# A cross-attention layer: layer inputs and encoder states turned by DMA transposes in place of TensorE

## The chip, the cores and the metric

The kernel runs on 1 core of a Trainium2 chip. The metric is the device time of one execution in microseconds (us). Five engines run their own instruction streams and meet at semaphores: PE (TensorE, matrix products and transposes, results in PSUM), ACT (ScalarE), DVE (VectorE), POOL (GpSimd), and SP, which here only issues DMAs, in order.

## The reference

One decoder layer, on 32 sequences of 128 tokens of width 512, 16 heads of 32:

```
ln  = layernorm(x, ln1);  q, k, v = split(ln @ w_qkv + b_qkv)
x   = x + attention(q, k, v, mask_self) @ w_ao + b_ao
ln  = layernorm(x, ln2);  q = ln @ w_q + b_q;  k, v = split(ctx @ w_kv + b_kv)
x   = x + attention(q, k, v, mask_cross) @ w_co + b_co
ln  = layernorm(x, ln3);  return x + gelu(ln @ w1 + b1) @ w2 + b2
attention: scores = q k^T / sqrt(32), scores * mask - 10000 * (1 - mask), softmax, times v
```

The inputs are float32: `x` and `ctx` (the encoder states) of 32 x 128 x 512, masks of 128 x 128.

## The kernel before, in words

**Precision.** The projections multiply float32 numbers as pairs of fp16 numbers: a value is split into a high half (the cast to fp16, made by ACT) and a low half (the value less its high half, made by DVE), and three products are added: low x high, high x low, high x high (`PASSES`). Weights are split once. Scores, softmax and probabilities times values are float32.

**Tiling.** A group `g` is two sequences (`b` = 0, 1). Groups 0 to 15 are the self layer, 16 to 31 the cross layer (`crosses(g)`), and 32 and 33 are the first two blocks of input of the MLP, whose norm and turning are done at the end of attention (`leads(g)`). Each group has 8 slots `n`, one for each sequence and each quarter of the heads. Every engine has a function `slot(g, n, cur, prev, nxt)` which lists by hand, in order, what the engine does in that slot, for the group before, this one and the next; `run` calls it, with two hardware loops of one group each for the steady groups.

**PE's order** in a group, as far as it matters: slot 0, output rows of sequence 0 of the group before (`outputs`); slot 1, values of sequence 0 (`values`, 12 matmuls of 512 columns); slot 2, first half of the values of sequence 1, four `weigh_values` of the group before (probabilities times values), second half of the values; slot 3, output rows of sequence 1 of the group before, scores of sequence 1 of this group; slots 4 to 7, keys and queries of the next group (`keys`, `queries`, one column block a slot), then its scores of sequence 0. A transpose of probabilities (`transpose_probs`) ends each slot.

**Turning.** Keys, queries and values contract over the width, so x (normed, in `xn`, tokens on partitions) and in the cross layer the encoder states (`enc_t`) must be turned: width on partitions. Before, PE does that in `flip_x` and `flip_enc`: four transposes of 128x128 float32 (L657) into the PSUM bank `ps_c`; ACT casts the bank to the high half (`high_flip`, L800 and L802) in `xT` or `encT`; DVE subtracts for the low half (`low_flip`, L916 and L918). The function `flips` says in which slot. In a self group both x flips stand in slot 2: one ahead of the second half of the values, one at the end of the slot. In a cross group x of sequence 0 is turned in slot 0, x of sequence 1 and the encoder states of sequence 0 in slot 2, the encoder states of sequence 1 in slot 3. `ps_c` also takes keys and values of sequence 0, so each flip waits until the bank has been read. The bank `ps_q` takes queries, values of sequence 1 and output rows.

**Other work.** DVE per slot scales the scores by the mask (L882), adds the mask and takes the maximum (L892), inverts the softmax sums (L901), and besides does the output rows (L909), the low half of the context (L918 on `a_cT`), layer norm of the group after next, and a look at (or a split of) a weight or encoder piece for later stages (L1113). ACT does the exponentials (L770), copies of probabilities (L761), values (L793), keys and queries (L784) and the high half of the context (L824). POOL normalises the probabilities (L1280). SP loads x, encoder states, masks, residual rows and pieces of weights, and stores rows of y; where a DMA overwrites a buffer, SP waits for its readers, and everything behind it in SP's order waits too.

Of the kernel before, what the change touches and what calls it, by code (L numbers as in the profile page):

```python
# [14 lines left out]
P = 128  # L15
# [46 lines left out]
def xattn_layer(nc, a, out):  # L62
# [22 lines left out]
    with ExitStack() as top:  # L85
# [115 lines left out]
        def mlp_split(k):  # L201
            return SPLIT_MLP + k + 1
# [16 lines left out]
        def load_norm(sp, st):  # L219

            for i, vec in enumerate(norms[st]):
# [8 lines left out]
        names = ("sc_done pt_done pv_done k_done q_done v_done o_done xT_done encT_done cT_done exp_done pT_copied "  # L230
                 "k_copied q_copied v_copied xTh_done encTh_done cTh_done scaled mask_begun masked  inverted normal "
                 "xTl_done encTl_done cTl_done stats_done aggr_done "
# [3 lines left out]
        def attention(st):  # L236
# [11 lines left out]
            m_add = buf("m_add", [P, GB, P])  # L248
            xT = buf("xT", [P, 2, KC, GB * P], F16)
# [49 lines left out]
            def flips(g, n, nxt, last):  # L299

                if not nxt:
                    inside = {(gN - 1, 4): (gN, 0), (gN - 1, 5): (gN, 1), (gN, 0): (gN + 1, 0), (gN, 1): (gN + 1, 1)}
# [3 lines left out]
                if opens(g + 1):  # L306
                    return [("enc" if last else "x", g + 1, n - 2)] if n in (2, 3) else []
# [107 lines left out]
            with nc.Block() as block:  # L415
                @block.sync
                def _(sp):
# [11 lines left out]
                    def load_enc(g, b):  # L429
                        if known(g, NG + 1):  # L430
                            sp.wait_ge(s["encT_done"], at((g - NG) * GB - GB + b + 1))
                        sp.dma_start(enc_t[:, b], a["ctx"][row(g, b)]).then_inc(enc_in[b], 16)

# [38 lines left out]
                    def slot(g, n, cur, prev, nxt):  # L472
# [46 lines left out]
                        pass_piece(g, n)  # L519
# [20 lines left out]
                def _(pe):  # L540
# [81 lines left out]
                    def values(g, b, half):  # L622
                        if half == 0:
                            if b == 0:
                                pe.wait_ge(s["k_copied"], at((g + 1) * KC))
                                if crosses(g) and not (isinstance(g, int) and g == gN - 1):
                                    pe.wait_ge(s["xTl_done"], at((g + 1) * GB + 1))
# [32 lines left out]
                    def flip_x(g, b):  # L660
                        pe.wait_ge(s["xn_done"], at(g * GB + b + 1))
                        if opens(g - 1) and (b == 1 or not crosses(g)):
                            pe.wait_ge(row_ready, 1 + crosses(g - 1))
                        if b == 1 and opens(g) and crosses(g):
                            pe.wait_ge(s["encTl_done"], 1)
                        elif b == 1:
                            pe.wait_ge(s["xTl_done"], at(g * GB + b))
                        elif leads(g) and g > gN:
                            pe.wait_ge(s["xTl_done"], g * GB)
                        elif leads(g) or known(g, 1) and not crosses(g - 1):  # L670
                            pe.wait_ge(s["v_copied"], at((g - 1) * GB + 1))
                        elif known(g, 1):
                            pe.wait_ge(s["k_copied"], at(g * KC))
                        if b == 1 and known(g, 1) and crosses(g - 1) and not leads(g):
                            pe.wait_ge(s["v_copied"], at((g - 1) * GB + 1))
                        flip(xn, b, "xT_done")

                    def flip_enc(g, b):
                        pe.wait_ge(enc_in[b], at(16 * (g - NG + 1)))
                        if opens(g):  # L680
                            pe.wait_ge(s["xTl_done"], g * GB + b + 1)
                        elif b == 0:
                            pe.wait_ge(s["xTl_done"], at(g * GB + GB))
                        else:
                            pe.wait_ge(s["encTl_done"], at((g - NG) * GB + b))
                        flip(enc_t, b, "encT_done")

                    def slot(g, n, cur, prev, nxt):
# [11 lines left out]
                        for what, k, b in flips(g, n, nxt, False):  # L700
                            (flip_x if what == "x" else flip_enc)(k, b)
# [12 lines left out]
                        for what, k, b in flips(g, n, nxt, True):  # L714
                            (flip_x if what == "x" else flip_enc)(k, b)
# [40 lines left out]
                def _(act):  # L756
# [38 lines left out]
                    def high_flip(dst_t, done, count, free, high, by=None):  # L795
                        act.wait_ge(s[done], at(count))
                        for name, value in free:
                            act.wait_ge(s[name], at(value))
                        if by is None:
                            nc.scalar.copy(dst_t, ps_c[:]).then_inc(s[high], 1)  # L800
                        else:
                            nc.scalar.activation(dst_t, ps_c[:], ACT.Copy, scale=by).then_inc(s[high], 1)  # L802

                    def flip_x(g, b):

                        free = [("q_done", g * KC)] if known(g, 1) else []
                        if leads(g):
                            free = [("sc_done", gN * GB)]
                        elif known(g, 1) and not crosses(g - 1):
                            free.append(("v_done", (g - 1) * GB + b + 1))  # L810
                        high_flip(x_cols(g, HI, b), "xT_done", g * GB + b + 1, free, "xTh_done")

# [1115 lines left out]
```

## Time and profile before

| | us |
|---|---|
| median of 3 runs (1701.03 to 1702.62) | 1701.32 |
| profiled execution, its own time | 1702.81 |
| its span, first to last instruction | 1700.9 |
| a steady self group (299.79 to 330.03 of the span) | 30.24 |
| a steady cross group (702.31 to 733.23) | 30.92 |
| first MLP product starts at | 1048.03 |
| busy in the span: PE 97%, DVE 72%, ACT 64%, POOL 42% | |

Durations in the rows below come from the profiled execution. In a timeline each row has the start, the duration, the engine and line, the operation with its output and inputs, and the number of instructions merged in the row; in brackets, how long the engine was idle ahead of it, and for whom. Matrix products are pipelined, so that rows of PE overlap.

### The profile page before, as it was taken

What the parts mean: (1) busy time and instruction counts of PE and PEld (TensorE: products, weight loads), DVE (VectorE), ACT (ScalarE), POOL (GpSimd) and SP (SyncE); (2) the same over time, 40 slices, a digit from 0 to 9 for tenths busy, and PEclk for the clock granted to TensorE, in tenths of its full rate; (3) what the DMA queues carried; (4) which work ended last, traced back from release to release, by engine and by line L of the source; (5) the groups of instructions that cost most, each with busy time, mean ns of one, the idle gap of its engine ahead of it and who ended that gap; (6) DMA issues with size and microseconds to landing.
All of it is one profiled execution on the core that took longest, in us unless ns stands there. A gap on an engine that the chain in (4) does not pass through costs nothing. (4 is left out here: it accounts for less than half of the span.)

```text
span 1700.9 us, 43083 instructions
## 1 busy us (share of the span) xinstructions
PE 1645.3 (97%) x14350; PEld 1135.4 (67%) x14350; DVE 1216.6 (72%) x3904; ACT 1091.5 (64%) x3259; POOL 708.2 (42%) x852
## 2 busy tenths in 40 slices
PE   3899999999999999999999997999999999999999
PEld 2567777677776776777777764456666666666665
DVE  6878878777776777888878775796656565666553
ACT  2678778788887787888888975553434344343433
POOL 0356656556565565565565662450212212020210
PEclk9899999999999999999999999999999999999999
DMA  5232223223232233333332312421101010201010
GB/s 164 85 119 91 89 87 96 93 88 96 83 104 69 67 111 110 102 102 105 102 115 98 109 61 95 127 111 53 51 26 58 20 56 19 64 13 63 1 50 26
DMA packets 85393, 135.11 MB, mean 79 GB/s; under 512 B 14208, under 2 KB 22400, under 8 KB 85248
## 3 DMA queue, kind: packets, MB, share of 16 engines
q1 hardware_dynamic: 83136, 129.04, 23.7%
q10 hardware_dynamic: 2112, 4.19, 0.7%
q8 instruction: 84, 1.38, 0.3%
q14 instruction: 61, 0.50, 0.1%
HBM read 108.02 MB, written 25.17 MB: 78 GB/s over the span
## 5 line engine op out<-in xcount | busy, mean ns | idle before, releaser
L1280 POOL TENSOR_TENSOR a_p_s<-a_p_s,a_rcp 128x512 f32<-128x512 f32 x256 | 266.6, 1042 | 404.9 <-DVE a_rcp L901 404.6
L770 ACT ACTIVATE a_p_s<-a_t_s,a_mx 128x128 f32<-128x128 f32 x1024 | 400.2, 398 | 8.3 <-DVE a_mx L892 8.3
L1565 PE MATMUL m_ps_y<-w,m_g_r 128*128 128x512 f16 x1536 | 345.0, 379 | 0.0
L892 DVE CUSTOM_DVE_ANT_0 a_t_s<-a_ps_s,a_m_add 128x128 f32<-128x128 f32 x1024 | 237.1, 288 | 49.8 <-DVE a_ps_s L882 49.4
L1565 PEld LDWEIGHTS m_ps_y<-w,m_g_r 128*128 128x128 f16 x1536 | 150.4, 98 | 167.0 <-issue 0.7
L1623 ACT ACTIVATE m_g_t<-parts,bias_cols,back 128x512 f32<-128x512 f32 x112 | 90.8, 811 | 240.1 <-DVE parts L1735 240.1
L770 ACT ACTIVATION_READ_ACCUMULATOR a_p_s<-a_t_s,a_mx 128x1 f32 x1024 | 198.8, 194 | 0.0
L1711 DVE SCALAR_TENSOR_TENSOR m_g_r<-m_g_t,up_by,m_g_r 128x512 f16<-128x512 f32 x128 | 110.6, 865 | 116.2 <-ACT m_g_r L1634 116.1
L582 PE MATMUL a_ps_q<-a_xT,w 128*128 128x256 f16 x1536 | 190.9, 275 | 0.0
L761 ACT COPY a_pT<-a_ps_t 128x512 f32<-128x512 f32 x256 | 149.2, 583 | 64.2 <-PE a_ps_t L561 63.8
L882 DVE TENSOR_TENSOR a_ps_s<-a_ps_s,a_m_mul 128x512 f32<-128x512 f32 x256 | 174.3, 681 | 17.7 <-PE a_ps_s L552 17.7
L593 PE MATMUL a_ps_q<-w,a_cT 128*128 128x512 f16 x768 | 181.7, 379 | 2.5 <-DVE a_cT L918 2.1
L582 PEld LDWEIGHTS a_ps_q<-a_xT,w 128*128 128x128 f16 x1536 | 148.5, 99 | 24.4 <-issue 6.1
L561 PE MATMUL a_ps_t<-ident,a_p_s 128*128 128x128 f32 x1024 | 155.9, 275 | 6.9 <-POOL a_p_s L1280 6.5
L561 PEld LDWEIGHTS a_ps_t<-ident,a_p_s 128*128 128x128 f32 x1024 | 123.0, 142 | 39.5 <-POOL a_p_s L1280 18.4
L1835 POOL TENSOR_TENSOR m_rstd<-m_mv,eps_t 128x1 f32<-128x1 f32 x28 | 5.4, 191 | 336.1 <-DVE m_mv L1757 336.1
L593 PEld LDWEIGHTS a_ps_q<-w,a_cT 128*128 128x128 f16 x768 | 71.3, 98 | 76.9 <-DVE a_cT L918 2.6
L582 PE MATMUL a_ps_c<-a_xT,w 128*128 128x256 f16 x768 | 97.0, 277 | 6.7 <-DVE w L1213 4.8
L784 ACT ACTIVATE qk<-a_ps_q,bias_cols,back 128x256 f32<-128x256 f32 x128 | 72.3, 564 | 43.7 <-PE a_ps_q L582 43.0
L1634 ACT ACTIVATE m_g_r<-m_g_t,up_by 128x512 f16<-128x512 f32 x128 | 92.6, 723 | 11.7
L582 PE MATMUL a_ps_c<-a_encT,w 128*128 128x256 f16 x768 | 94.4, 273 | 1.0 <-issue 0.6
L1515 PE MATMUL m_ps_h<-m_xo_odd,w 128*128 128x256 f16 x768 | 89.1, 273 | 0.0
(151 smaller groups left out, 2954.6 us busy)
## 6 DMA issues: line engine op xcount, KB each, us to landing
w_stage<-in_w SPq DMA_DIRECT2D x64, 256.0 KB, 3.3
a_x_t<-in_x SPq DMA_DIRECT2D x32, 256.0 KB, 2.6
a_res_t<-in_x SPq DMA_DIRECT2D x32, 256.0 KB, 3.1
x_after_self<-a_y_t SPq DMA_DIRECT2D x32, 256.0 KB, 2.1
w_stage<-in_ctx SPq DMA_DIRECT2D x32, 256.0 KB, 3.1
a_x_t<-x_after_self SPq DMA_DIRECT2D x32, 256.0 KB, 2.6
a_enc_t<-in_ctx SPq DMA_DIRECT2D x32, 256.0 KB, 3.4
a_res_t<-x_after_self SPq DMA_DIRECT2D x32, 256.0 KB, 2.9
```

The lines of the kernel that those rows point to most:

```text
L561: last = nc.tensor.transpose(ps_t[:, j], p_s[:, n % 2, j], ident[:])
L582: last = nc.tensor.matmul((ps_c if unit == WK else ps_q)[:, 0:GB], weights(g, hw)[:, unit, kc, c * P:(c + 1) * P], xt[:, hx, kc], start=(k ...
L593: last = nc.tensor.matmul(bank, lhs(hx, kc), weights(g, hw)[:, unit, kc], start=(k == 0), stop=(k == len(steps) - 1))
L761: nc.scalar.copy(pT[:, n % KC], ps_t[:]).then_inc(s["pT_copied"], 1)
L770: last = nc.scalar.activation(p_s[:, n % 2, j], t_s[:, n % 2, j], ACT.Exp, scale=-1.0, bias=mx[:, n % 2, j:j + 1], accum_out=sums[:, n % 2 ...
L882: nc.vector.tensor_tensor(ps_s[:, :, c], ps_s[:, :, c], m_mul[:, b].unsqueeze(1).to_broadcast([P, HQ, P]), ALU.mult).then_inc(s["scaled"], 1)
L892: last = nc.vector.tensor_tensor_reduce(out=t_s[:, n % 2, j], in0=ps_s[:, j, c], in1=m_add[:, b], scale=-1.0, scalar=LEAST, op0=ALU.add, o ...
L1280: nc.gpsimd.tensor_tensor(p_s[:, n % 2], p_s[:, n % 2], rcp[:, n % 2].unsqueeze(2).to_broadcast([P, HQ, P]), ALU.mult).then_inc(s["normal" ...
L1565: last = nc.tensor.matmul(ps_y[b][:], g_r[:, k % 4, hg, b * P:(b + 1) * P], w2[hw][:, j // KC, j % KC], start=(k == 0 and x == 0), stop=(k ...
L1623: nc.scalar.activation(g_t[:, k % 2], src, ACT.Gelu_apprx_tanh, bias=bias_cols[:, UP, j:j + 1], scale=back[:, UP, 0:1]).then_inc(m["gelu_d ...
L1634: nc.scalar.activation(g_r[:, k % 4, HI], g_t[:, k % 2], ACT.Copy, scale=up_by[:, SG:SG + 1]).then_inc(m["gh_done"], 1)
L1711: nc.vector.scalar_tensor_tensor(out=g_r[:, k % 4, LO], in0=g_t[:, k % 2], scalar=up_by[:, SG:SG + 1], in1=g_r[:, k % 4, HI], op0=ALU.mult ...
```

## The change

PE no longer turns layer inputs or encoder states in attention. ACT and DVE split `xn` and `enc_t` as they lie, tokens on partitions, into two new fp16 buffers `x_s` and `enc_s` (high and low half side by side). SP then issues DMA transposes, one for each half, from there into `xT`, `encT` or the MLP's `mlp_xT`, each of which stays a single buffer for each sequence: a transpose may start when the splits are done and the last reader of the group before has read (queries, or values where those read the buffer). The keys wait for the transposes of both sequences. The slots of the splits (`splits`) and of the issues (`turns`) are new; the encoder states are loaded a group earlier (slot 3 of the group two ahead). The hardware loops stay loops of one group.

```diff
+            x_s = buf("x_s", [P, GB, 2, H], F16)
+            enc_s = buf("enc_s", [P, GB, 2, H], F16)
...
-            def flips(g, n, nxt, last):
+            def splits(g, n, nxt, last):
...
+                if isinstance(g, int) and g < 0:
+                    return [("x", g + 1, int(last))] if n == 2 else []
                 if not crosses(g + 1):
-                    return [("x", g + 1, int(last))] if n == 2 else []
...
+                    first = 1 if isinstance(g, int) and g == 0 else 0
+                    return [("x", g + 1, n - first)] if n in (first, first + 1) and last else []
                 if last:
-                    return [("enc", g + 1, 0)] if n == 2 else []
-                return {0: [("x", g + 1, 0)], 2: [("x", g + 1, 1)], 3: [("enc", g + 1, 1)]}.get(n, [])
+                    return {0: [("enc", g + 1, 0)], 1: [("x", g + 1, 1)]}.get(n, [])
+                return {0: [("x", g + 1, 0)], 2: [("enc", g + 1, 1)]}.get(n, [])
+
+            def turns(g, n, nxt):
...
+                if not crosses(g + 1):
+                    return [("x", g + 1, n - 2)] if n in (2, 3) else []
+                return {1: [("x", g + 1, 0)], 2: [("enc", g + 1, 0), ("x", g + 1, 1)],
+                        3: [("enc", g + 1, 1)]}.get(n, [])
...
+                    def turn_x(g, b):
+
+                        if leads(g):
+                            sp.wait_ge(s["sc_done"], gN * GB)
+                        elif known(g, 1) and not crosses(g - 1):
+                            sp.wait_ge(s["v_done"], at((g - 1) * GB + b + 1))
+                            sp.sem_inc(s["split_seen"], 1)
+                        elif known(g, 1):
+                            sp.wait_ge(s["q_done"], at(g * KC))
+                            sp.sem_inc(s["split_seen"], 1)
+                        sp.wait_ge(s["xl_done"], at(g * GB + b + 1))
+                        sp.sem_inc(s["split_seen"], 1)
+                        for h in (HI, LO):
+                            sp.dma_start_transpose(x_cols(g, h, b), x_s[:, b, h]).then_inc(x_turned[b], 16)
+
+                    def turn_enc(g, b):
+
+                        if known(g, NG + 1):
+                            sp.wait_ge(s["v_done"], at((g - 1) * GB + b + 1))
+                            sp.sem_inc(s["split_seen"], 1)
+                        sp.wait_ge(s["encl_done"], at((g - NG) * GB + b + 1))
+                        sp.sem_inc(s["split_seen"], 1)
+                        for h in (HI, LO):
+                            sp.dma_start_transpose(encT[:, h, :, b * P:(b + 1) * P], enc_s[:, b, h]
+                                                   ).then_inc(enc_turned[b], 16)
...
-                        if n == 0 and cur and nxt and crosses(g + 1):
-                            load_enc(g + 1, 0)
-                            load_enc(g + 1, 1)
+                        if n == 3 and cur and nxt and crosses(g + 2) and not (isinstance(g, int) and g + 2 >= gN):
+                            load_enc(g + 2, 0)
+                            load_enc(g + 2, 1)
+                        if not (isinstance(g, int) and g <= 0) and nxt and n == 3:
+                            for what, k, b in turns(g, n, nxt):
+                                (turn_x if what == "x" else turn_enc)(k, b)
                         if n == 3 and cur and nxt:
                             load_mask(g + 1, 0)
                             load_mask(g + 1, 1)
                         if n in (2, 5) and prev:
                             store(g - 1, n // 5)
+                        if not (isinstance(g, int) and g <= 0) and nxt and n != 3:
+                            for what, k, b in turns(g, n, nxt):
+                                (turn_x if what == "x" else turn_enc)(k, b)
...
                     def keys(g, c):
                         if c == 0:
-                            pe.wait_ge(s["xTl_done"], at((g + 1) * GB))
-                            if crosses(g):
-                                pe.wait_ge(s["encTl_done"], at((g - NG + 1) * GB))
+                            for b in range(GB):
+                                pe.wait_ge(x_turned[b], at((g + 1) * 32))
+                                if crosses(g):
+                                    pe.wait_ge(enc_turned[b], at((g - NG + 1) * 32))
+                            if known(g, 1):
+                                pe.wait_ge(s["v_copied"], at((g - 1) * GB + 1))
...
-                    def flip(src, b, done):
-                        for kc in range(KC):
-                            last = nc.tensor.transpose(ps_c[:, kc], src[:, b, kc * P:(kc + 1) * P], ident[:])
-                        last.then_inc(s[done], 1)
...
+                    def split_x(g, b):
+
+                        act.wait_ge(s["xn_done"], at(g * GB + b + 1))
+                        if known(g, 1):
+                            act.wait_ge(x_turned[b], at(g * 32))
+                        nc.scalar.copy(x_s[:, b, HI], xn[:, b]).then_inc(s["xh_done"], 1)
...
+                    def split_x(g, b):
+                        dve.wait_ge(s["xh_done"], at(g * GB + b + 1))
+                        nc.vector.tensor_tensor(x_s[:, b, LO], xn[:, b], x_s[:, b, HI], ALU.subtract
+                                                ).then_inc(s["xl_done"], 1)
...
+                        if k == 0:
+                            for b in range(GB):
+                                pe.wait_ge(x_turned[b], 32 * (2 * NG + MB // GB))
```

The encoder's splits are the same with the scale of the encoder states (`up_by`). The slots of the last two groups and of the start (`splits` and `turns` with `nxt` false or `g` below 0) follow the same pattern.

## Rows read from the trace of the kernel before

**Rows 1.** Stretches, one steady group each: engines' busy us (instructions), clock, DMA share, GB/s.
```profile
299.79:330.03 30.24, 30.22 (x315) 21.85 (x313) 24.18 (x101) 24.09 (x86) 17.94 (x23) 1.00 0.28 91
...
702.31:733.23 30.92, 30.92 (x322) 22.74 (x321) 25.54 (x103) 25.24 (x88) 17.96 (x22) 1.00 0.33 106
```
**Rows 2.** Timeline of PE, a self group, slots 2 to 4.
```profile
305.22 0.66 PE L657 MATMUL a_ps_c<-ident,a_xn 128*128 128x128 f32 x4
305.71 1.46 PE L593 MATMUL a_ps_q<-w,a_xT 128*128 128x512 f16 x6
...
307.50 0.63 PE L657 MATMUL a_ps_c<-ident,a_xn 128*128 128x128 f32 x4
307.97 2.75 PE L593 MATMUL a_ps_q<-w,a_cT 128*128 128x512 f16 x12
310.74 0.66 PE L561 MATMUL a_ps_t<-ident,a_p_s 128*128 128x128 f32 x4
...
312.44 1.48 PE L582 MATMUL a_ps_c<-a_xT,w 128*128 128x256 f16 x12
```
**Rows 3.** Timeline of PE, the last attention group, which has no flip there.
```profile
1017.70 1.47 PE L593 MATMUL a_ps_q<-w,a_encT 128*128 128x512 f16 x6
...
1019.93 2.75 PE L593 MATMUL a_ps_q<-w,a_cT 128*128 128x512 f16 x12 [0.33 <-ACT a_v_t L793]
1022.52 0.60 PE L561 MATMUL a_ps_t<-ident,a_p_s 128*128 128x128 f32 x4
1023.05 1.17 PE L552 MATMUL a_ps_s<-qk 32*128 32x128 f32 x32
```
**Rows 4.** Timeline of PE, a cross group, slots 0 to 4.
```profile
700.14 0.60 PE L657 MATMUL a_ps_c<-ident,a_xn 128*128 128x128 f32 x4
700.58 1.46 PE L593 MATMUL a_ps_q<-w,a_cT 128*128 128x512 f16 x6
...
704.90 0.60 PE L561 MATMUL a_ps_t<-ident,a_p_s 128*128 128x128 f32 x4
...
708.23 1.46 PE L593 MATMUL a_ps_q<-w,a_encT 128*128 128x512 f16 x6
...
714.10 1.17 PE L552 MATMUL a_ps_s<-qk 32*128 32x128 f32 x32
715.20 1.48 PE L582 MATMUL a_ps_c<-a_encT,w 128*128 128x256 f16 x12
```
**Rows 5.** Timeline of DVE, the same cross group: its low halves.
```profile
701.47 0.69 DVE L916 TENSOR_TENSOR a_xT<-a_ps_c,a_xT 128x512 f16<-128x512 f32 x1 [0.58 <-ACT a_xT L800]
...
708.58 0.69 DVE L918 SCALAR_TENSOR_TENSOR a_cT<-a_ps_o,a_cT 128x512 f16<-128x512 f32 x1 [0.50 <-ACT a_cT L824]
...
711.40 0.75 DVE L918 SCALAR_TENSOR_TENSOR a_encT<-a_ps_c,up_by,a_encT 128x512 f16<-128x512 f32 x1 [1.53 <-ACT a_encT L802]
```
**Rows 6.** Timeline of SP's queue (issue times); then the page's issues, us to landing.
```profile
17.27 0.51 SPq L214 DMA_DIRECT2D bias_cols<-in_b_q  x1
17.81 2.09 SPq L214 DMA_DIRECT2D bias_cols<-in_b_kv  x1
...
716.52 0.36 SPq L451 DMA_DIRECT2D x_after_cross<-a_y_t  x1
...
727.05 0.86 SPq L432 DMA_DIRECT2D a_enc_t<-in_ctx  x2
...
x_after_self<-a_y_t SPq DMA_DIRECT2D x32, 256.0 KB, 2.1
...
bias_cols<-in_b_q SPq DMA_DIRECT2D x1, 2.0 KB, 6.2
```
**Rows 7.** Timelines of DVE and PE at the start, before the first group.
```profile
18.68 0.69 DVE L916 TENSOR_TENSOR a_xT<-a_ps_c,a_xT 128x512 f16<-128x512 f32 x1 [2.64 <-ACT a_xT L800]
21.26 0.69 DVE L916 TENSOR_TENSOR a_xT<-a_ps_c,a_xT 128x512 f16<-128x512 f32 x1 [1.89 <-ACT a_xT L800]
...
30.56 2.72 PE L582 MATMUL a_ps_c<-a_xT,w 128*128 128x256 f16 x12 [4.79 <-DVE w L1213]
```

More of the change, by code:

```diff
@@ L229, in xattn_layer @@
         stored = [sem(f"stored{b}") for b in range(GB)]
[L230 to L232 removed]
+        x_turned = [sem(f"x_turned{b}") for b in range(GB)]
+        enc_turned = [sem(f"enc_turned{b}") for b in range(GB)]
+        names = ("sc_done pt_done pv_done k_done q_done v_done o_done cT_done exp_done pT_copied "
+                 "k_copied q_copied v_copied xh_done ench_done cTh_done scaled mask_begun masked  inverted normal "
+                 "split_seen xl_done encl_done cTl_done stats_done aggr_done "
                  "rstd_done spread_out stats_seen xn_done centred eps_added y_done mask_ready res_ready")
@@ L518, in slot @@
                             load_params(sp, UP)
-                        pass_piece(g, n)
+                        if isinstance(g, int) and g <= 0 or not nxt:
+                            pass_piece(g, n)
+                            for what, k, b in turns(g, n, nxt):
+                                (turn_x if what == "x" else turn_enc)(k, b)
+                        else:
+                            pass_piece(g, n)
                         if (g, n) == (0, 0):
@@ L793, in copy_values, with split_enc @@
                         nc.scalar.copy(v_t[:, b], ps_v[b]).then_inc(s["v_copied"], 1)
[L795 to L811, printed above, removed]
-                    def flip_enc(g, b):
-                        free = [("k_done", g * KC), ("v_done", (g - 1) * GB + b + 1)] if known(g, NG + 1) else []
+                    def split_x(g, b):
[3 more added lines that the diff above has]
+                        nc.scalar.copy(x_s[:, b, HI], xn[:, b]).then_inc(s["xh_done"], 1)
+                    def split_enc(g, b):
+                        act.wait_ge(enc_in[b], at(16 * (g - NG + 1)))
+                        if known(g, NG + 1):
+                            act.wait_ge(enc_turned[b], at((g - NG) * 32))
                         if opens(g):
                             act.wait_ge(scales_ready, W_CROSS)
-                        high_flip(encT[:, HI, :, b * P:(b + 1) * P], "encT_done", (g - NG) * GB + b + 1, free,
-                                  "encTh_done", up_by[:, ENC:ENC + 1])
+                        nc.scalar.activation(enc_s[:, b, HI], enc_t[:, b], ACT.Copy, scale=up_by[:, ENC:ENC + 1]
+                                             ).then_inc(s["ench_done"], 1)
                     def high_context(g, b):
@@ L838, in slot @@
                             split_weights(g, n)
-                        for what, k, b in flips(g, n, nxt, False):
-                            (flip_x if what == "x" else flip_enc)(k, b)
+                        for what, k, b in splits(g, n, nxt, False):
+                            (split_x if what == "x" else split_enc)(k, b)
                         if n in (1, 2) and cur:
@@ L846, in slot @@
                             split_weights(g, n)
-                        for what, k, b in flips(g, n, nxt, True):
-                            (flip_x if what == "x" else flip_enc)(k, b)
+                        for what, k, b in splits(g, n, nxt, True):
+                            (split_x if what == "x" else split_enc)(k, b)
                         if not (cur or prev) and n >= 4:
@@ L987, in slot @@
                             low_context(g, 0)
-                        for what, k, b in flips(g, n, nxt, False):
-                            (flip_x if what == "x" else flip_enc)(k, b)
+                        for what, k, b in splits(g, n, nxt, False):
+                            (split_x if what == "x" else split_enc)(k, b)
                         if cur or prev or n < 4:
@@ L993, in slot @@
                             invert_sums(0, 1)
-                        for what, k, b in flips(g, n, nxt, True):
-                            (flip_x if what == "x" else flip_enc)(k, b)
+                        for what, k, b in splits(g, n, nxt, True):
+                            (split_x if what == "x" else split_enc)(k, b)
                         if not (cur or prev) and n >= 4:
```

70 lines of the change are left out of this document (19 added, 51 removed).

## The prediction, made before the changed kernel ran

> **What bounds the kernel now.** I read the page's busy table first, then the table by stretches, then the timeline of TensorE (PE) through one group of each attention layer, and only then the timelines of ScalarE (ACT), VectorE (DVE) and the DMA queue (SP) beside it. The reader is to see in [rows 1] that PE is busy through all of a self group of 30.24 us and a cross group of 30.92 us, at a granted clock of 1.00 (the 2.4 GHz level), while DVE and ACT have 5 to 6 us to spare in each. So attention is paced by what PE is given to do; the MLP behind it is not touched by the change. A PE instruction's true cost is the step from its start to the next one's start, since the printed durations overlap.
>
> **The change part by part.** The sum is made against the profiled execution, 1702.81 us (1.9 us around the span of 1700.9), 0.09% above the median of 1701.32.
>
> *Flips that leave PE, self layer.* Two flips (four 128x128 transposes each) stand in every steady group. The first steps on by 305.71-305.22 = 0.49 us, the second by 307.97-307.50 = 0.47 [rows 2]. The second is no gain: the output rows of the group before, which come next, write the bank that ACT's copy of the values must have emptied. The last attention group shows this, as it has no flip there: PE waits 0.33 us for that copy, and from the second half of the values to the output rows it takes 1019.93-1017.70 = 2.23 us [rows 3], against 307.97-305.71 = 2.26 with the flip. Behind the output rows the self group loses 2.77-2.59 = 0.18 us to the next transposes (307.97 to 310.74, against 1019.93 to 1022.52), because DVE comes late out of the two low halves. In the new order those stand in slots 0 and 1, where ACT has idle time, so I let the 0.18 go. Gain: 0.49+0.03+0.18 = 0.70 us; the first keys start at 311.74 in place of 312.44.
>
> *Cross layer.* Four flips. The first costs 700.58-700.14 = 0.44 [rows 4], the second 0.49 as in the self group; a third, behind the values, again only covers the copy, and a fourth stands inside the output rows. The second half of the values would start at 708.23-0.93 = 707.30, and the copy lets the output rows go 2.23 later, at 709.53. DVE's low half of the context is a second gate. It started at 708.58 [rows 5]; a split of 0.69 now comes ahead of it in slot 1 and the wait of 0.50 for ACT goes, with some 0.1 for ACT's extra cast: it ends near 709.55, so the output rows start at 709.65. With 2.59 for them, 0.53 to the scores [rows 3] and 1.10 to the keys (714.10 to 715.20), the keys come at 713.87 in place of 715.20: 1.33 us. ACT's casts and DVE's subtracts themselves are moved, not added (an x split reads SBUF in place of PSUM); they stay inside the spare 5 us.
>
> *The wait that is added.* The keys of slot 4 now wait for DMA transposes. For the self layer the last pair may start when the values of slot 2 are done (305.22+1.46 = 306.7), and the keys want it at 311.74: 5.0 us. For the cross layer the last pair is the encoder's second half. It needs its low half, which DVE now makes in slot 2 behind the context: 709.5 plus 0.7 is 710.2. On SP the loads of the next encoder states stand ahead of it, 0.43 each [rows 6], the second of them waiting for the same low half: the pair starts at 710.7 at the earliest, 3.2 us before the keys want it.
>
> *What a transposing DMA costs* is not in this trace. A plain one holds SP for 0.36 us, a bias column (512 separate pieces) for 0.51, and for 2.09 when the queue is full. Landing after the issue is 2.1-0.36 = 1.75 us for a store that reads SBUF, and 6.2-0.51 = 5.7 for a bias column [rows 6]. I take 1.2 us of SP for each transpose, the middle, since the source is cut into many pieces as a column is, but the queue is not full in a steady group (DMA share about 0.3 in [rows 1]); and 1.75 for the landing, from the store, which is nearest as it reads SBUF through the same queue. A pair then takes 2x1.2+1.75 = 4.15 us from its first issue.
>
> Self: 306.8+4.15 = 310.95, before 311.74, no stall. Cross, along SP: x half 0 from 701.5 (its low half, [rows 5]) to 703.9; the store of y to 704.25; encoder half 0 from 704.5 (values of half 0 done, 704.90-0.44) to 706.9; x half 1 to 709.35; the weight or look piece to 709.7; first encoder load to 710.1; second from 710.3 to 710.65; encoder half 1 from 710.75 to 713.15; landed 714.9, keys at 715.0. That is 1.1 late, and 0.2 ahead of 715.20. What stands behind these on SP (masks, residuals, later pieces) lands a slot or more before it is used, so nobody on the path waits; DVE's look in slot 3 may wait up to 1 us, covered as DVE then only reaches the next scale at about the time the scores are ready. Without that cover it would add the 1 us to a group.
>
> *Ends.* At the start DVE waited 2.64 and 1.89 us ahead of its two low halves, as flip, cast and subtract took turns in one bank [rows 7]. The second wait goes, and of the first at least the 0.49 of a flip: 2.4 us, by which the weight split that releases the first keys at 30.56 is earlier. The four transposes, ready for SP at about 18.5, are in at 18.5+4.8+1.75 = 25, under that. In the drain four flips go from a chain that mostly waits for softmax, 1 us.
>
> Sum: 15 self transitions x 0.70 = 10.5; 16 cross x 0.2 = 3.2; 2.4; 1.0: 17.1 us. 1702.81-17.1 = 1685.7, and on the median's level **1684 us**.
>
> **Rivals.**
> *Cheap transposes.* SP is held for a plain 0.43 and nothing is late: cross gains its whole 1.33, 21.3 in place of 3.2, in all 35.2: 1666 us. For it: a plain DMA of 256 KB, as much as a pair moves, lands in 2.1. Against it: no DMA of the trace reorders elements but the columns, and they are dear. The Trainium skill (page "DMA: Bandwidth & Descriptors", section "Latency and other measured facts") gives DMA transposes 261 GB/s; by an estimate from that, a pair's 256 KB is about 1.0 us of data, which is this rival.
>
> *SP becomes the bound of the cross groups (the other side).* Eight transposes are issued in a row there, so their price counts eight times. At 2.09 each the same walk goes: x half 0 to 705.7, store 706.05, encoder half 0 to 710.25, x half 1 to 714.4, piece and two loads to 715.6, the last pair to 719.8, keys at 721.6: 6.4 us late x 16 = 102; self keys at 312.75, 0.3 x 15 = 5; less 3 for the ends: 1805 us. A landing of 5.7 with 1.2 of issue gives cross 718.95 (+3.75 x 16) and self 314.9 (+2.45 x 15), 1795 us. It decides from about 1.4 us a transpose (there cross is 0.9 later than before, which eats the self layer's gain and the ends'), or a landing of some 2.7. For it: one queue, in order, behind waits. Against: the 0.36 rows. The Trainium skill (page "VectorE: DVE Perf Modes", section "The three transpose paths") puts a 128x128 2-byte block at 1309 ns by DMA and 390 on TensorE. The trace has 0.11 to 0.12 us a block on TensorE (0.44 to 0.49 for four, in four-byte elements), so for that path the measurement decides and not the page; if the DMA's blocks went one by one, an estimate from the page is 5.2 us a DMA and 42 us for the eight of a cross group, longer than the group, and a time near 1980.
>
> *The PE time goes, but the chain through DVE takes its place.* DVE is busy 24.2 of 30.24, and its masks gate the scores; if the split in slot 1 made the masks late by what the flips give, the time stays, 1701. Against it: the waits of 0.50 and 1.53 for ACT's casts of PSUM [rows 5], which are what goes.
>
> **How the numbers follow.** Forecast 0.40 (itself 1673 to 1697: 1.0 to 1.4 us a transpose), cheap 0.23, SP bound 0.29, no change 0.08. About 0.2% (3.4 us) is what a measurement of this kernel can tell from no change. Faster: 0.23, plus 0.37 of the forecast's 0.40: 0.60; within: 0.08+0.02 = 0.10; slower: 0.29 and 0.01: 0.30. The range goes from 1662, a little under the cheap case, to 1750, about halfway to the dear ends, since the SP case holds mostly prices between 1.4 and 2; that leaves some 0.05 below and 0.14 above.
>
> **What would show it.** Right: no transposes of xn or of encoder states left on PE in attention; PE idle only in front of the first keys, some 1.1 us in a cross group and none in a self group, put down to a DMA; waits of 0.3 us of the output rows for the copied values; transposes on SP near 1.2 us each. Wrong: PE idle ahead of the keys in self groups too, or several us in cross groups; SP held longer than 1.4 a transpose; DVE's masks ending later against the scores than before; or a self group shorter than 29.3 us, by which the copy would not have been a gate.

## The result, and the profile after

The changed kernel takes 1747.52 us (median; 1745.37 to 1752.76) against 1701.32: a ratio of 1.0279 [1.0265, 1.0292], 2.8% slower. The forecast was 1684, 1% faster, so its sign is wrong; 1747.5 lies just inside the stated range, on the side of the rival.

The profiled execution has a span of 1745.7 us (before: 1700.9). The page's busy table, DMA queue and one of the costliest groups; in the last, what follows the second bar is the engine's idle time just before these products and what ended it:

```profile
span 1745.7 us, 42625 instructions
PE 1621.8 (93%) x13950; PEld 1101.3 (63%) x13950; DVE 1221.2 (70%) x3904; ACT 1085.6 (62%) x3259; POOL 722.6 (41%) x852
...
q1 hardware_dynamic: 191936, 155.28, 31.9%
...
L636 PE MATMUL a_ps_c<-a_encT,w 128*128 128x256 f16 x768 | 109.4, 300 | 48.0 <-DMA a_encT<-a_enc_s 47.6
```

PE now stands idle for 47.6 us ahead of the cross keys, until the turned encoder states have landed. The table by stretches says where: one steady self group, one steady cross group, and three pieces of that cross group (columns as in [rows 1]):

```profile
299.79:329.19 29.40, 29.16 (x305) 20.98 (x304) 24.01 (x101) 23.80 (x87) 18.39 (x23) 1.00 0.38 110
...
707.05:741.32 34.27, 30.82 (x306) 21.62 (x305) 26.15 (x103) 25.19 (x89) 18.44 (x23) 0.95 0.48 127
...
722.76:726.49 3.73, 1.18 (x33) 0.99 (x33) 3.20 (x14) 2.13 (x9) 1.04 (x1) 0.93 0.96 194
726.49:729.02 2.53, 2.53 (x12) 1.78 (x13) 2.26 (x11) 0.00 (x0) 1.71 (x2) 0.50 0.85 272
729.02:731.00 1.98, 1.98 (x18) 1.78 (x17) 1.55 (x2) 0.86 (x2) 1.59 (x2) 0.92 0.87 253
```

The self group went from 30.24 us to 29.40, the gain that was meant. The cross group went from 30.92 to 34.27 (both against [rows 1]). In its middle PE works 1.18 us out of 3.73, with the DMA engines 96% busy, and then runs the first keys at a granted clock of 0.50, the 1.2 GHz level, where [rows 1] have 1.00. PE's timeline through that group (start, duration; in brackets the idle time ahead and what ended it):

```profile
717.24 1.47 PE L647 MATMUL a_ps_q<-w,a_encT 128*128 128x512 f16 x6
718.55 0.60 PE L615 MATMUL a_ps_t<-ident,a_p_s 128*128 128x128 f32 x4
719.64 2.76 PE L647 MATMUL a_ps_q<-w,a_cT 128*128 128x512 f16 x12 [0.49 <-DVE a_cT L937]
722.24 0.60 PE L615 MATMUL a_ps_t<-ident,a_p_s 128*128 128x128 f32 x4
722.76 1.17 PE L606 MATMUL a_ps_s<-qk 32*128 32x128 f32 x32
726.49 2.74 PE L636 MATMUL a_ps_c<-a_encT,w 128*128 128x256 f16 x12 [2.55 <-DMA a_encT<-a_enc_s]
729.02 1.64 PE L636 MATMUL a_ps_q<-a_xT,w 128*128 128x256 f16 x12
730.50 0.60 PE L615 MATMUL a_ps_t<-ident,a_p_s 128*128 128x128 f32 x4
...
748.62 0.66 PE L615 MATMUL a_ps_t<-ident,a_p_s 128*128 128x128 f32 x4 [0.41 <-POOL a_p_s L1289]
```

Set beside [rows 4], three things differ. The keys wait 2.55 us. The first keys and queries then take 4.01 us to the next transposes (726.49 to 730.50), where the same work takes 2.63 at the full clock. And early in most cross groups (748.62 is in the next one) PE waits some 0.4 us for POOL's normalised softmax.

The queue that feeds the keys, in the same group:

```profile
714.68 2.50 SPq L474 DMA_TRANSPOSE a_encT<-a_enc_s  x2
717.44 2.50 SPq L464 DMA_TRANSPOSE a_xT<-a_x_s  x2
720.19 0.37 SPq L513 DMA_DIRECT2D w_stage<-in_w  x1
720.76 0.86 SPq L449 DMA_DIRECT2D a_enc_t<-in_ctx  x2
721.88 2.50 SPq L474 DMA_TRANSPOSE a_encT<-a_enc_s  x2
```

SP is held from 714.68 to 724.38, with 0.20 to 0.26 us between the rows. The low half that the last pair turns was ready at 720.2, so from there on the pair waits for its place in the queue and for nothing else.

The account of the 44.8 us between the spans, by the distances between the scores of the groups (the gap ahead of the keys is what they come later than 1.10 us after the start of the second scores, where they follow without a wait):
- start: the first scores come at 43.95 for 46.69, -2.7;
- the self groups: -8.6 in all (0.84 in a steady one, less what the first two groups and one more lose, where the turned x lands late);
- the group in which the self layer passes over to the cross layer: +4.3;
- the 15 cross groups behind it: 31.20 us each on average before, 34.58 now, +50.7. By parts, each as a mean: first to second scores 16.60 to 15.94, the gap ahead of the keys 0.05 to 2.91, keys to the next scores 13.45 to 14.63;
- from the last scores to the first MLP product: 24.98 to 26.85, +1.9;
- the MLP: -0.7.

### The profile page after: what moved, and what is told of

The parts are those of the page before. It is cut to its first block and busy times, and to the rows that moved or that the text cites. A ratio compares the mean times of both kernels' runs of the same rounds, so it can differ in the third digit from the quotient of the medians.

```text
span 1745.7 us, 42625 instructions
## 1 busy us (share of the span) xinstructions
PE 1621.8 (93%) x13950; PEld 1101.3 (63%) x13950; DVE 1221.2 (70%) x3904; ACT 1085.6 (62%) x3259; POOL 722.6 (41%) x852
## 5 line engine op out<-in xcount | busy, mean ns | idle before, releaser
L636 PE MATMUL a_ps_q<-a_xT,w 128*128 128x256 f16 x1536 | 195.4, 278 | 0.0
L636 PE MATMUL a_ps_c<-a_encT,w 128*128 128x256 f16 x768 | 109.4, 300 | 48.0 <-DMA a_encT<-a_enc_s 47.6
L636 PEld LDWEIGHTS a_ps_c<-a_encT,w 128*128 128x128 f16 x768 | 80.4, 106 | 64.7 <-issue 50.8
L804 ACT ACTIVATE qk<-a_ps_c,bias_cols,back 128x256 f32<-128x256 f32 x128 | 71.3, 557 | 76.8 <-PE a_ps_c L636 76.8
```

The lines of the kernel that those rows point to most:

```text
L636: last = nc.tensor.matmul((ps_c if unit == WK else ps_q)[:, 0:GB], weights(g, hw)[:, unit, kc, c * P:(c + 1) * P], xt[:, hx, kc], start=(k ...
L804: nc.scalar.activation(dst_t[:, c], (ps_c if unit == WK else ps_q)[:, 0:GB].rearrange("p b t -> p (b t)"), ACT.Identity, scale=by, bias=bi ...
```

## The experiments

Seven variants of the changed kernel, three rounds each, in two groups of runs; each group had the kernel before on its own chip (1701.26 and 1700.59 us). Theory A is that the cross keys are late because SP must issue eight transposes, a piece and two loads in order, and the last pair stands at the end. The rival readings are that the transposes themselves are slow to land, that the low half of the encoder states is what comes last, that moving things on SP only moves the wait, and that what is lost is PE's clock and not the queue. The times in each heading are median and range; ratios are to the kernel before.

**One transpose for both halves: 1700.9 us (1695.7 to 1704.8), ratio 0.9993 [0.9982, 1.0005].**

```
-  for h in (HI, LO):
-      sp.dma_start_transpose(x_cols(g, h, b), x_s[:, b, h]).then_inc(x_turned[b], 16)
+  sp.dma_start_transpose(x_both(g, b), x_s[:, b].rearrange("p h f -> p (h f)")).then_inc(x_turned[b], 16)
   ... the same for enc_s; the waits count 16 for 32
```

> One DMA transpose turns both halves of a sequence (256 KB), in place of two of 128 KB: half the issues, the same data. Theory A (SP's serial issue time holds the last encoder transposes of a cross group, 1.25 us for each of eight): if SP is held per DMA, 5 us of the walk go, the gap ahead of the cross keys (2.9 us a group in the changed kernel) vanishes and with it the slow keys behind it (1.2 us a group): about 1747 - 16 x 4.1 = 1680 us. If SP is held by the bytes, a DMA takes 2.5 and nothing changes: 1747. Theory B (moving and landing the data is the limit, not the issue): the gap stays above 2 us, 1735 to 1747. Theory C (the low half of the encoder states, made in slot 2, is what comes last): the gap stays, as that does not move: 1745.

SP and then PE, a cross group of this kernel:

```profile
791.45 1.23 SPq L469 DMA_TRANSPOSE a_xT<-a_x_s  x1
792.93 0.37 SPq L518 DMA_DIRECT2D w_stage<-in_w  x1
793.50 1.58 SPq L455 DMA_DIRECT2D a_enc_t<-in_ctx  x2
795.45 1.25 SPq L479 DMA_TRANSPOSE a_encT<-a_enc_s  x1
```

```profile
797.14 1.17 PE L611 MATMUL a_ps_s<-qk 32*128 32x128 f32 x32
799.30 1.48 PE L641 MATMUL a_ps_c<-a_encT,w 128*128 128x256 f16 x12 [0.98 <-DMA a_encT<-a_enc_s]
```

A transpose of 128x1024 (256 KB) holds SP for 1.23 to 1.25 us, as one of 128x512 did. Half the number of issues took 46.6 us off and brought the mean gap ahead of the cross keys from 2.91 us to 1.22. It is the count of transposes that SP pays for, not their bytes. The run fell 21 us short of theory A's 1680. The loads (1.58 us here, as the second waits for the same low half) still stand ahead of the last turn. And the halved issue is not all won at the end of the walk, since a larger transpose lands later (median from issue 3.1 us for x and 3.6 for the encoder, against 2.5 and 2.6): from the issue of the last turn to the keys it is 3.85 us here, for 4.61 from the first issue of the pair above.

**The last turn ahead of the loads and of the piece of slot 2: 1740.6 us (1736.7 to 1743.9), ratio 1.0221 [1.0201, 1.0242].**

```
+  turns(g, 3); pass_piece(g, 2)      # cross groups: the piece leaves slot 2
   load_enc(g + 2, 0); load_enc(g + 2, 1)
-  turns(g, 3)
```

> In slot 3 of a cross group SP issues the last encoder transposes first; the two loads of the next encoder states and the piece of slot 2, which stood ahead of them (1.13 and 0.57 us), come behind. Theory A: the gap ahead of the cross keys shrinks by about 1.7 us a group, from 2.9 to some 1.2, and part of the slow keys goes: 1747 - 16 x 1.7 - 0 to 18 = 1702 to 1720 us. Theory B (data and landing): 1740 to 1747. Theory C (low half last): the issue cannot move by more than 0.2, 1744.

DVE, then PE:

```profile
683.33 0.69 DVE L1124 TENSOR_REDUCE fresh<-w_stage 128x1 f32<-128x512 f32 x1 [4.05 <-DMA w_stage<-in_w]
```

```profile
681.54 1.48 PE L638 MATMUL a_ps_c<-a_encT,w 128*128 128x256 f16 x12 [0.29 <-DMA a_encT<-a_enc_s]
685.07 1.52 PE L638 MATMUL a_ps_q<-a_xT,w 128*128 128x256 f16 x12 [2.05 <-DVE a_y_t L922]
686.39 1.05 PE L617 MATMUL a_ps_t<-ident,a_p_s 128*128 128x128 f32 x4
687.24 2.73 PE L638 MATMUL a_ps_c<-a_encT,w 128*128 128x256 f16 x12
```

The time is what theories B and C gave, but the keys' wait went as theory A has it (0.29 us here; mean gap 0.92); the time came back elsewhere. DVE's look at the weight piece now waits 4.05 us for it. The output row behind the look on DVE is late by as much, the queries wait 2.05 us for the bank that it empties, and the clock falls there (2.73 us for twelve products that take 1.48). Keys to scores grew from 14.63 to 16.15. The stall that this reordering removed showed up at what was moved back.

**Products that nothing reads, ahead of the keys' wait: 1732.7 us (1730.9 to 1737.1), ratio 1.0179 [1.0162, 1.0196].**

```
   # cross groups, slot 4, c == 0, before the wait for the turned blocks
+  pe.wait_ge(s["v_copied"], ...)
+  for _ in range(20):  nc.tensor.matmul(ps_c[:, 0:GB], <weights>, <256 columns of weights>, start=True, stop=True)
```

> PE runs 20 products that nothing reads (256 columns, some 2.2 us) ahead of its wait for the transposes in each cross group from the second on; nothing else changes. Theory of the clock: the transposes land as late as before, but PE does not stand idle for over 2 us and keeps its clock; from the keys to the next scores a cross group takes 13.45 us again in place of 14.63 on average: 15 x 1.2 = 18 us less, 1730 us. Rival (the keys are slow since the DMAs take the memory's time, or for another reason that idle time does not make): no change, 1747; or slower by what the added products overshoot the gap, 1750.

PE:

```profile
721.27 2.36 PE L657 MATMUL a_ps_c<-w 128*128 128x256 f16 x20
723.93 1.47 PE L636 MATMUL a_ps_c<-a_encT,w 128*128 128x256 f16 x12 [0.30 <-DMA a_encT<-a_enc_s]
725.23 1.47 PE L636 MATMUL a_ps_q<-a_xT,w 128*128 128x256 f16 x12
```

The gap is not shorter (3.15 us on average, filled with this work), but the keys behind it take 1.47 us in place of 2.74, and keys to scores is 13.44 in the steady groups, as before the change (13.68 on average). The run is 14.9 us faster than the change; the clock costs 15 x 1.18 = 17.7 by the account above. In the profiles the 15 cross groups win 14.2 us from the keys to the scores and lose 3.6 to the longer gap. So the lower clock is a second loss that the stall brings with it, and the smaller of the two.

**One transpose for both halves, with the turn ahead of loads and piece: 1696.3 us (1694.0 to 1701.3), ratio 0.9973 [0.9961, 0.9985].** The two edits above together.

> One DMA for both halves, and the slot-3 order with the transposes first. Theory A: nothing is late; self groups 29.4 us as in the changed kernel, cross groups at 31.2 - 0.65 = 30.5; start 2.7 earlier, drain 1.9 longer: 1701 - 2.7 - 12 - 10 + 2 = 1678 us, no more than 3 us below the kernel with one DMA alone. Theory B: 1730 or more.

DVE and PE:

```profile
795.12 0.69 DVE L1129 TENSOR_REDUCE fresh<-w_stage 128x1 f32<-128x512 f32 x1 [2.68 <-DMA w_stage<-in_w]
```

```profile
796.87 1.48 PE L643 MATMUL a_ps_q<-a_xT,w 128*128 128x256 f16 x12 [1.04 <-DVE a_y_t L927]
```

The gap ahead of the keys is gone (0.16 us), but the look of DVE again waits for the late piece (2.68 us) and passes 1.04 of it on to PE. Theory A's 1678 missed by 18 us for the reason that the run before had shown: two things were moved, and one of them was needed early. The next runs move only the other.

**The encoder loads alone behind the last turn, two transposes as in the change: 1710.4 us (1708.4 to 1721.3), ratio 1.0066 [1.0042, 1.0090].**

```
+  turns(g, 3)
   load_enc(g + 2, 0); load_enc(g + 2, 1)
-  turns(g, 3)
```

> Two transposes per block as in the change; only the two encoder loads are issued behind slot 3's last turn instead of ahead of it, and the piece of slot 2 stays where it is. Theory A (the keys wait for what SP issues ahead of the last turn): the two loads hold SP for 0.86 us, so the turn issues 0.9 us earlier, the mean gap ahead of the cross keys falls from 2.91 to about 2.0, and with part of the lower clock gone (keys to next scores 14.63 to about 14.3) a cross group falls by about 1.2 us: 1747 - 18 = about 1729 us. Rival (whatever is moved on SP comes back as another wait, as when the piece was moved too): 1740 us or more, with a wait of DVE or ACT that is not in the trace of the change.

SP, and PE's first keys, in a steady cross group:

```profile
706.35 0.37 SPq L513 DMA_DIRECT2D w_stage<-in_w  x1
707.04 2.51 SPq L474 DMA_TRANSPOSE a_encT<-a_enc_s  x2
709.75 0.96 SPq L449 DMA_DIRECT2D a_enc_t<-in_ctx  x2
```

```profile
711.05 1.48 PE L636 MATMUL a_ps_c<-a_encT,w 128*128 128x256 f16 x12 [0.95 <-DMA a_encT<-a_enc_s]
```

```profile
693.21:724.50 31.29, 29.45 (x306) 20.92 (x305) 25.36 (x103) 25.20 (x89) 18.48 (x23) 1.00 0.49 139
```

(The last row is the stretch of this group, columns as in [rows 1].) The move of two loads took 37 us off, twice what theory A gave them. The pair comes 0.69 us behind the piece for 1.69, so 1.00 us is SP's time. From the pair's first issue to the keys it is 4.01 us for 4.61 (721.88 to 726.49 in the change), so another 0.60 is landing: two loads of 256 KB that are issued just ahead delay the transposes behind them (over the cross groups with a wait, the medians of this distance are 4.57 and 4.00). With 0.95 us left of the stall the clock stays at 1.00 in this group, and that gives back the third part, 1.4 us. DVE's look waits twice in this group (1.11 and 1.01 us, for 1.09 and 0.17 in the group of the change), but keys to scores is 13.45, so this costs nothing: the rival falls, and the earlier loss was the piece's.

**One transpose for both halves, loads alone behind: 1679.3 us (1678.2 to 1681.0), ratio 0.9876 [0.9859, 0.9892].** Diff: the first edit and the one just above.

> One transpose per block for both halves (256 KB), and only the encoder loads behind slot 3's turn; the piece of slot 2 stays. Theory A: the 1.58 us that the loads held SP for ahead of the last turn go, the mean gap of 1.22 ahead of the cross keys falls to about 0.2, keys to next scores to 13.45, and a cross group takes 15.93 + 1.10 + 0.2 + 13.45 = 30.7 us for 31.98: 1701 - 15 x 1.3 = about 1681 us. It also tells which of the two moves cost the look of DVE its wait: by theory A it was the piece, so the look waits at most about 1 us and keys to scores stays short. Rival (the loads, coming later, hold up the encoder split and the turn of the next group): keys late again or 14.5 from keys to scores, 1696 us as with both moves.

The mean gap ahead of the keys is 0.20 us and keys to scores 13.45; in the steady groups there is no wait for the transposes at all, and a cross group takes 30.27 us. That was theory A's number (1681). The 0.20 is one group alone: another DMA (`a_all_most`, 384 KB) was issued there 0.69 us ahead of the last turn, the turn landed 6.02 us after its issue for about 3.06 in the steady groups, and PE waited 2.80. What is left against the predicted gain shows at the head of the group, DVE and POOL side by side in the change:

```profile
710.13 0.69 DVE L926 TENSOR_TENSOR a_x_s<-a_xn,a_x_s 128x512 f16<-128x512 f32 x1
710.73 1.76 DVE L931 SCALAR_TENSOR_TENSOR a_enc_s<-a_enc_t,up_by,a_enc_s 128x512 f16<-128x512 f32 x1
...
713.02 0.15 DVE L912 RECIPROCAL a_rcp<-a_sums 128x4 f32<-128x4 f32 x1
...
719.42 0.74 DVE L931 SCALAR_TENSOR_TENSOR a_enc_s<-a_enc_t,up_by,a_enc_s 128x512 f16<-128x512 f32 x1
```

```profile
710.15 1.79 POOL L1297 TENSOR_TENSOR a_res_t<-a_res_t,bias_row 128x512 f32<-128x512 f32 x1
713.25 1.04 POOL L1289 TENSOR_TENSOR a_p_s<-a_p_s,a_rcp 128x512 f32<-128x512 f32 x1 [1.31 <-DVE a_rcp L912]
```

The encoder split takes 1.76 us in slot 0, where POOL's residual addition runs beside it until 711.94, and 0.74 in slot 2, where POOL has only an operation on one column. The x split, which starts 0.02 us ahead of the same addition, takes its usual 0.69. In slot 0 the encoder split stands ahead of the reciprocal, for which POOL's normalise waits, and PE behind POOL (0.40 us in the steady cross groups, 0.31 to 0.54 in most others, 1.64 in the first).

**The same, with the encoder split of slot 0 behind the inversion of slot 1: 1675.3 us (1674.2 to 1677.7), ratio 0.9847 [0.9830, 0.9863].**

```
   # DVE, slot 0:  splits(g, 0) of the encoder leaves the slot
   invert_sums(*lag(g, 1, 2))
+  split_enc(g + 1, 0)
   output_row(g - 1, 0)
```

> As the run with one transpose per block and the loads behind, and on DVE the encoder split of slot 0 (1.76 us beside POOL's residual addition) goes behind the inversion of slot 1. Theory C (the split beside POOL makes the inversion late by about 1 us, POOL's normalise after it, and PE waits 0.4 to 0.5 us for it in each cross group): the split takes about 0.75, PE's wait for POOL's normalise goes, and a cross group falls by 0.3 to 0.5 us, 5 to 7 us in all: about 1675 us if the run beside it gives 1681. Rival (PE's wait only moves to the next late thing, or the split slows whatever it lies beside): within 2 us of the run beside it.

PE, a cross group from the second to the fourth slot, and the group's stretch:

```profile
712.48 2.75 PE L652 MATMUL a_ps_c<-w,a_encT 128*128 128x512 f16 x12
715.07 0.60 PE L620 MATMUL a_ps_t<-ident,a_p_s 128*128 128x128 f32 x4
715.51 1.46 PE L652 MATMUL a_ps_q<-w,a_encT 128*128 128x512 f16 x6
...
720.27 2.76 PE L652 MATMUL a_ps_q<-w,a_cT 128*128 128x512 f16 x12 [0.46 <-DVE a_cT L942]
...
723.40 1.17 PE L611 MATMUL a_ps_s<-qk 32*128 32x128 f32 x32
724.50 1.48 PE L641 MATMUL a_ps_c<-a_encT,w 128*128 128x256 f16 x12
```

```profile
708.34:737.95 29.61, 29.15 (x305) 20.99 (x305) 24.87 (x103) 24.89 (x89) 18.87 (x23) 1.00 0.54 146
```

The wait for POOL is gone from the steady groups (715.07 has none), and first to second scores falls from 15.71 to 15.06 us, more than the 0.3 to 0.5 expected. A steady cross group takes 29.61. The split did not fall to the expected 0.75: it takes 1.08 in this group, beside the end of POOL's addition and the start of its normalise. Off the path, that costs nothing. The medians differ by 4.0 us and not by 5 to 7; the times of the two kernels do not overlap. In the profiles the 15 cross groups gained 7.1 us, but the spans differ by 0.5 (1675.9 for 1676.4): the rest is lost again in stretches that the edit does not touch, as from the last scores to the MLP (27.2 us for 25.2, with the last output rows at the lower clock, 4.13 us for 2.76) and in the MLP (2.9 us). The profiled execution is the slowest of four here and the fastest of four there. This version is 25 us faster than the kernel before on the same chip, and 72 faster than the change.

## Why the prediction was wrong

**What held.** The price of a transpose on SP: 1.2 us was taken from between two far rows of [rows 6], and the median is 1.25 (1.19 to 2.65). That it fits is luck: the reason given was the many pieces of the source, and twice the data in one transpose holds SP no longer. The start: 2.7 us for 2.4. The self group, whose own prediction was 30.24-0.70 = 29.54 against 29.40; the output rows wait for ACT's copy of the values, as [rows 3] had it, there 0.33 and here 0.24:

```profile
327.29 1.47 PE L647 MATMUL a_ps_q<-w,a_xT 128*128 128x512 f16 x6
328.59 0.60 PE L615 MATMUL a_ps_t<-ident,a_p_s 128*128 128x128 f32 x4
329.43 2.76 PE L647 MATMUL a_ps_q<-w,a_cT 128*128 128x512 f16 x12 [0.24 <-ACT a_v_t L813]
```

The wait of DVE's look in slot 3 came out at 1.09 us and cost nothing, though not quite as said: DVE's next scale starts 0.73 us after the scores end (724.66 and 723.93), and PE stands waiting for the keys until 726.49. The run that made the wait 4.05 showed what this cover is worth. And the PE time that the flips free in a cross group, predicted 1.33 us, is there in the steady groups once nothing is late: 16.37 us from first to second scores before, 15.06 in the last experiment, 1.31. There the encoder split stands in another place than the prediction had it, and the mean over the 15 groups is 1.03.

**The step that failed: "Cross, along SP".** It put the keys 1.1 us late (715.0 against 713.87). In the steady group above they are 2.63 us behind PE (2.91 on average). The price of one transpose was not the cause; the steps between were. All times are set side by side from the first scores of the group (697.73 before, 707.05 after). Two transposes take 2.76 us from pair to pair (714.68 to 717.44), where the walk steps 2.40 to 2.45: the 0.26 us between pairs, in which SP handles its waits (717.18 to 717.44), had been left out, and 1.20 stood for 1.25. That is 0.3 us, twice. (SP's first encoder pair was also 0.86 late: it follows the store, which waits for the output row, and on DVE this stands behind the encoder split.) From the piece to the last pair it is 1.69 us for the 1.40 of the walk. And from that pair's first issue to the keys it is 4.61 for 4.25: the landing was taken from a store with nothing ahead of it, and behind two loads it is longer; without them it was 4.01, below what I had taken. Against all this, PE itself wants the keys 0.67 later than the prediction had it. 1.13 + 0.86 + 0.36 + 0.30 + 0.29 + 0.36 - 0.67 = 2.63. At 15 x (2.86-1.1), the growth of the mean gap against the forecast's, this term alone is 26 us. Put into the forecast's own sum it makes 17.1 us of gain a loss of 9.

**Two terms that the prediction did not have.** The stall brings a lower clock with it: 1.18 us a cross group on average, 17.7 us; the run with unread products gave 14.2 of it back from the keys to the scores. I priced late keys at their lateness alone, though the granted clock of 1.00 in [rows 1] was the clock of a PE that never waits. The Trainium skill (page "TensorE: Matmul & The Clock Gate", section "HAM oscillation — how this bites in real kernels") tells of a loop in which each wait for a DMA leaves the work behind it at the lower clock; this trace shows the same in 11 of the 15 cross groups: keys to scores takes 14.71 to 15.77 us there, and 13.43 in the other four. The other is on DVE: "ACT's casts and DVE's subtracts themselves are moved, not added". Moved into slot 0, the encoder split met POOL's residual addition, took 1.75 to 1.76 us for 0.74 in eight of the groups, and stood ahead of the reciprocal that POOL waits for. First to second scores gained 0.66 where 1.33 was predicted: 15 x 0.67 = 10 us. The last experiment, which moved this split, got 0.65 back in the steady groups and 0.36 on average. The spare 5 us of DVE were an average, and the split landed where there was no spare. The prediction noted that the splits now read SBUF in place of PSUM and gave it no price. The Trainium skill (page "GPSIMD Engine Reference", section "1. Specifications") says that GpSimd's way to SBUF is shared with VectorE and that a DVE instruction with two SBUF inputs contends on it. Both inputs of the encoder split lie in SBUF since the change, one of them in PSUM before; the trace agrees, with 1.76 us beside POOL's addition for 0.74 beside its one-column operation.

**The ends.** The crossing group lost 4.3 us for the 0.2 gained that it had been given, by the same queue (a gap of 5.5 us ahead of its keys; 1.2 in the last experiment). The drain was to gain 1.0 and lost 1.9. The flips there lay inside waits for POOL's softmax: where PE waited 1.15 us behind a flip, it now waits 3.24 without one, at the same place. In the run with one transpose per block the stretch had the same mean granted clock as before the change, 0.93, and took the same 25.0 us, so the flips were worth nothing there; in the change it had 0.75, and six products of the output rows there took 2.74 us for 1.47, and the second product of probabilities and values 1.94 for 1.17. So the loss is read as the lower clock's; no run set this clock alone.

With self groups at -8.6 for the -10.5 predicted, the differences are 26 + 18 + 10 + 4.5 + 2.9 + 1.9, less 1.1 for start and MLP: 62 us. The span of the change is 61.9 above the forecast's (1745.7 against 1685.7-1.9 = 1683.8).

**The rival on the other side.** "SP becomes the bound" was the right mechanism, at less than half its price. Its point of decision was wrong. It was put at 1.4 us a transpose or a landing of 2.7; the median transpose is 1.25 us and the median landing 2.5 to 2.6 from the issue, or about 1.3 from the end of the hold, as the prediction counted it, so by that test the change should have been faster. The point had been worked out from the walk, and so lay too high by what the walk left out. The Trainium skill (page "VectorE: DVE Perf Modes", section "The three transpose paths") has 1309 ns for a 128x128 block of two-byte elements by DMA. Blocks that go one by one at that pace, which the prediction priced, are not what the trace shows: four blocks held SP for 1.25 us and eight for the same, and the median DMA of four was in after 2.5.

The rival of cheap transposes is what the last experiment comes near to (1675 for 1666), with half as many of them and two moves, one on SP and one on DVE.

## What to carry to other kernels

When work leaves a full engine for a queue, walk the queue with everything on it, the gaps between instructions too, and price lateness at the bottleneck as the wait plus the lower clock behind it. A queue in order can be paid by the number of its instructions and not by their bytes, as here: first make them fewer, then put what is needed last behind what is needed first, one move at a time, since each instruction moved back has a reader of its own. And spare time of an engine is to be looked for in the slot, beside what its neighbours do there.

## What the runs showed that was not expected

- A transposing DMA from SBUF to SBUF in two-byte elements holds SP for 1.25 us with 128 KB and with 256 KB alike; plain loads of 256 KB in the same queue take 0.33 to 0.5. Landed, counted from the issue, in 2.5 to 2.6 us (128 KB) and 3.1 to 3.6 us (256 KB), medians. By the issue, 256 KB in 1.25 us is 210 GB/s, and 128 KB is 105. The Trainium skill (page "DMA: Bandwidth & Descriptors", section "Latency and other measured facts") gives DMA transposes 261 GB/s; both rates of issue lie below it, the smaller at less than half.
- Two loads of 256 KB just ahead of a pair of transposes put its landing back by 0.60 us in the groups shown.
- Behind a wait of some 2 to 6 us the granted clock was often 0.50 for the next few us, and a stall of 2.6 us cost 1.4 more; behind waits of about 1 us it stayed at 1.00. It was not so each time: in the change the work behind waits of 3.51 and 2.62 us took 13.43 us, the full clock, and behind others of 4.04 and 2.62 it took 15.73 and 15.08; with one transpose and the loads behind, it took 13.43 behind 2.87. What decides between them is left open.
- The same subtraction on DVE takes 0.74 us by itself, and 1.76 where it starts 0.58 us into POOL's addition. The addition itself takes 1.79 us there, where the median of its 64 is 1.28, as the x split stood just ahead of it. In another group (604.35) the two start 0.01 us apart, and it is the x split that takes 1.82 and the addition 1.27: in these rows one of the two goes at its usual pace and the other is held. That they contend is read from these rows and from the run that moved the split; no run took the POOL operation away.
